# A block-sparse attention layer: the masks of far key blocks as rows of the scores' contraction

## Chip, cores and metric

The kernel runs on one core of a Trainium2 chip. The metric is the device time of one execution in microseconds, the median of several runs; a profile of one execution comes beside it.

## What is computed

Two sequences of 2048 tokens with 1024 features go through a layer norm, then through block-sparse attention with 32 query heads and 8 key/value heads of 32 features, and beside it through a dense layer with a routed low-rank adapter, which gates the attention's result. What the change touches is the mask of the attention (cut from the reference):

```python
nb = seq_len // BLOCK                       # BLOCK 64, LOCAL_BLOCKS 16, VERT_STRIDE 8
bmask = (kb <= qb) & ((qb - kb < LOCAL_BLOCKS) | ((kb + 1) % VERT_STRIDE == 0))
emask &= i[:, None] >= i[None, :]
...
scores = jnp.einsum('bqhd,bkhd->bhqk', q, k) * SM_SCALE
scores = jnp.where(mask[None, None], scores, jnp.finfo(scores.dtype).min)
probs = jax.nn.softmax(scores, axis=-1)
ctx = jnp.einsum('bhqk,bkhd->bqhd', probs, v).reshape(B, S, HIDDEN)
```

A query block sees the 16 latest key blocks and, of the older ones, every eighth ("vertical") block. There are 32 blocks in a sequence, so the key blocks that can be 16 or more blocks away from a query are the first 16 of them.

## The kernel before, in words

Four parts run one after the other: `project` (layer norm, queries, keys and values in an fp16 high and low half), `route` (the adapter's weights), `attend` and `finish` (output layer, gate).

`attend` works in 16 groups, a group being one key/value head of one sequence with its 4 query heads; a pass of its loop does two groups (slots 0 and 1 of `q_stack` and `k_stack`), 8 passes in all. The stacks hold three products of the halves as 96 contraction rows. Row 96 (`STACK`) carries the softmax shift: -max/SHIFT in `q_stack`, the constant SHIFT in `k_stack`, which POOL writes once with two memsets at the attention's start (L1204); PE, DVE and POOL wait for that through `set_up`.

A group has four chunks of 512 queries. There are two streams of work for PE:

- the **maxima**, by tile of 128 queries: `max_bank` (L1429) multiplies 96 rows of queries with keys into one of three PSUM banks, DVE takes the maximum (`take`, L1325). After a chunk's last bank DVE folds its partial maxima (`fold`: a reduction L1330 and a `tensor_scalar` L1333 that gives `shift`). Three banks later (after the last chunk of a group: at once) PE turns `shift` into a row (`max_row`, L1436), DVE casts it (L1340), and SP places it by four DMAs in row 96 of `q_stack`. This stream runs about a chunk ahead of the next.
- the **scores**, by unit of 128 keys and up to 512 queries: `scores` (L1450) contracts 97 rows, ACT exponentiates (L1282) into one of six buffers, PE multiplies with the values (L1461), POOL adds up to three units (L1240, L1244) and PE sums these over the keys (`sums`, L1485). When a chunk's sums are complete, DVE inverts them (L1378, L1381, L1384), POOL splits the context (L1219 to L1222). Twice in a pass, between the pieces of an inversion, DVE also subtracts the high half of an output weight, a 128x1024 `scalar_tensor_tensor` (`w_lo`, L1390).

Masks are added in PSUM by matmuls of their own with the identity as weights: `mask_q` and `mask_k` for the diagonal, `mask_late` for the far piece of a tile's maxima, `mask_early` for the far query blocks of a unit, with the number of these in `far`:

```python
if far:
    mms.append((dst[:, BLK * (n - far):BLK * n].rearrange("p (a w) -> p a w", w=BLK), ident_bf[:, :],
                mask_early[:, :].unsqueeze(1).to_broadcast([P, far, BLK])))
```

The order of all this is the same list on every engine. `attention_order` makes it when the program is built: it steps through a model of PE, ACT, DVE and POOL and picks at each step a bank, a row, a scores matmul, values or sums, whichever is ready and preferred. `work_of` gives the costs in columns; a unit's scores cost `27 * n + 27 * far`, plus 56 with a diagonal, and a bank with a mask 56 more.

In `route`, POOL's one instruction is an all-reduce (L964) that DVE's chain of small operations waits for (L983 to L1015); then PE turns the weights (L938, L943) and DVE makes `zstack` (L1020, L1024). SP loads the first group's stacks meanwhile (L372 to L377).

Of the kernel before, what the change touches and what calls it, by code (L numbers as in the profile page):

```python
# [13 lines left out]
P = 128  # L14
# [28 lines left out]
STACK = 3 * HD  # L43
ZROWS = 3 * RANK + 3
# [10 lines left out]
def is_vertical(block):  # L55
    return (block + 1) % VERT == 0


def max_banks(t):
# [97 lines left out]
def work_of(kind, item):  # L157
# [163 lines left out]
def mk_recurrent_d1(nc, x, w1, b_qk, b_v, w_out, b_out, b_ffn, adapter_out, limes, limes_t, rope, consts, out):  # L321
# [9 lines left out]
    with ExitStack() as whole:  # L331
# [9 lines left out]
        mask_early = keep("mask_early", [P, BLK], BF16)  # L341
        mask_late = keep("mask_late", [P, BLK], BF16)
# [5 lines left out]
        with ExitStack() as stage:  # L348
# [4 lines left out]
                    v_parts, ident32, ident16, ident_bf, pair_odd, mask_q, mask_k, mask_early, mask_late,  # L353
# [5 lines left out]

            q_stack = [for_attention(f"q_stack{i}", [STACK + 1, QH, S], F16) for i in range(2)]  # L360
            k_stack = [for_attention(f"k_stack{i}", [STACK + 1, S], F16) for i in range(2)]
            v_slot = [for_attention(f"v_slot{i}", [P, NT, HD], F32) for i in range(2)]
            qk_loaded = [in_attention.enter_context(nc.semaphore(f"qk_loaded{i}")) for i in range(2)]
# [15 lines left out]
            route(nc, limes, stages, both, ident32, pair_odd, zstack, load_group, banks)  # L379
        with ExitStack() as stage:  # L380
# [3 lines left out]
                   ident16, ident_bf, mask_q, mask_k, mask_early, mask_late, banks)  # L384
# [4 lines left out]
def project(nc, x, w1, b_qk, b_v, rope, consts, limes_t, adapter_out, b_ffn, q_parts, k_parts, xt_parts,  # L389
            v_parts, ident32, ident16, ident_bf, pair_odd, mask_q, mask_k, mask_early, mask_late,  # L390
# [7 lines left out]
    with ExitStack() as ctx:  # L398
# [275 lines left out]
        def _(dve):  # L674
# [41 lines left out]
            for dst, at, w in ((ident32, 0, P), (ident16, 0, P), (ident_bf, 0, P), (pair_odd, P, P),  # L716
                               (mask_q, 2 * P, P), (mask_k, 3 * P, P), (mask_early, 4 * P, BLK),
                               (mask_late, 4 * P + BLK, BLK)):
# [90 lines left out]
        def _(pe):  # L809
# [13 lines left out]
            pe.wait_ge(c_ready, 8)  # L823
# [56 lines left out]
def route(nc, limes, stages, both, ident32, pair_odd, zstack, load_group, banks):  # L880
# [3 lines left out]
    with ExitStack() as ctx:  # L884
# [21 lines left out]
        zp = sb("zp", [RANK, STEPS, TG], F32)  # L906

# [12 lines left out]
        zp_done = sem("zp_done")  # L920

# [39 lines left out]
        @block.gpsimd  # L961
        def _(pool):
            pool.wait_ge(reduced_tops, 1)
            nc.gpsimd.partition_all_reduce(top_all[:, :], tops[:, :], P, RMAX).then_inc(all_reduced, 1)  # L964

# [65 lines left out]
def attend(nc, ctx_parts, w_out, w_hi, w_lo, q_stack, k_stack, v_slot, qk_loaded, load_group,  # L1031
           ident16, ident_bf, mask_q, mask_k, mask_early, mask_late, banks):
# [14 lines left out]
    with ExitStack() as ctx:  # L1047
# [92 lines left out]
        def _(sp):  # L1140
# [14 lines left out]
            def place_row(r, k, n, c, slot):  # L1155
# [3 lines left out]
                for h in range(QH):  # L1159
                    sp.dma_start(q_stack[slot][STACK:STACK + 1, h, c * TG:(c + 1) * TG],  # L1160
# [147 lines left out]
        def _(dve):  # L1308
# [5 lines left out]
            dve.wait_ge(set_up, 5)  # L1314
# [79 lines left out]
        def _(pe):  # L1394
            pe.sem_inc(values_done, VAL0)
            pe.sem_inc(summed, ONE0)
            pe.wait_ge(set_up, 5)
# [9 lines left out]
            def max_bank(r, k, bank, slot):  # L1407
# [31 lines left out]
            def scores(r, k, s, u, h):  # L1439
# [6 lines left out]
                if far:  # L1446
# [301 lines left out]
```

## Time and profile before

| what | before |
|---|---|
| median of 3 runs | 3336.67 us (3331.5 to 3341.0) |
| profiled execution: span | 3337.4 us |
| PE busy | 3056.3 us, 92% of the span |
| DVE busy | 1909.6 us, 57% |
| POOL busy | 1605.9 us, 48% |
| ACT busy | 1298.9 us, 39% |

The page states no time of the profiled execution outside its span, so the span stands for that execution; it is 0.7 us above the median. The loop of the attention takes the largest part of it. Matmuls overlap: what one costs PE is read from the distance between the starts of two neighbours, while a group's mean is how long one is in flight. PEclk is the granted clock as a share of 2.4 GHz; the lower level, 1.2 GHz, reads 0.5 there.

### The profile page before, as it was taken

To read this page: it belongs to the slowest core of one execution; us is meant where nothing else is said; L and a number is where in the kernel's file an instruction comes from. 1 tells how busy PE (TensorE), PEld (TensorE's weight loads), DVE (VectorE), ACT (ScalarE), POOL (GpSimd) and SP (SyncE) were. 2 spreads that over 40 slices of the span, in tenths; PEclk is the share of its full clock that TensorE was granted. 3 is DMA by queue.
4 is the path that set the end of the run, shared out by engine and by line. 5 is a ranking of instruction groups with operands and counts; after the bars stand their busy time and mean duration, and the time that the engine had idled before them with its cause. 6 is when DMAs were issued, how large, how long until landed. Compare 5 with 4: busy or idle time off the path is not lost. (4 is left out here: it accounts for less than half of the span.)

```text
span 3337.4 us, 65182 instructions
## 1 busy us (share of the span) xinstructions
PE 3056.3 (92%) x21486; PEld 1366.1 (41%) x21486; DVE 1909.6 (57%) x3052; ACT 1298.9 (39%) x2870; POOL 1605.9 (48%) x682
## 2 busy tenths in 40 slices
PE   5999999589889889889889889999899799999999
PEld 3555555234334334334334333333333344444444
DVE  6566665577767767677677677677677311111111
ACT  3222222245556556556456456555555300000000
POOL 1222222147767767667667668678677411111111
PEclk9999999679989989889899899899999899999999
DMA  7222322222022022022022112202202323131320
GB/s 241 98 95 106 136 70 72 46 37 41 11 45 44 11 41 44 11 42 44 15 47 35 27 35 35 39 22 38 45 14 38 144 82 119 65 120 67 120 80 29
DMA packets 121603, 204.71 MB, mean 61 GB/s; under 512 B 13697, under 2 KB 87553, under 8 KB 117058
## 3 DMA queue, kind: packets, MB, share of 16 engines
q1 hardware_dynamic: 107458, 166.91, 19.5%
q10 hardware_dynamic: 13824, 33.56, 2.8%
q8 instruction: 197, 3.23, 0.4%
q14 instruction: 124, 1.02, 0.1%
HBM read 123.08 MB, written 77.07 MB: 60 GB/s over the span
## 5 line engine op out<-in xcount | busy, mean ns | idle before, releaser
L1325 DVE TENSOR_REDUCE partial<-bank 128x1 f32<-128x512 f32 (+4 forms) x1810 | 1117.9, 664 | 462.4 <-PE bank L1429 455.4
L1282 ACT ACTIVATE probs<-bank 128x512 f32<-128x512 f32 (+6 forms) x2368 | 1004.5, 487 | 849.2 <-PE bank L1450 838.5
L1240 POOL TENSOR_TENSOR added<-probs 128x2048 f32<-128x2048 f32 (+1 forms) x192 | 651.7, 3394 | 527.4 <-PE bank L1485 274.2
L1450 PE MATMUL bank<-q_stack,k_stack 97*128 97x512 f16 (+6 forms) x2368 | 683.8, 339 | 27.5 <-issue 21.7
L1429 PE MATMUL bank<-k_stack,q_stack 96*128 96x512 f16 (+4 forms) x2623 | 635.3, 326 | 51.0 <-DVE partial L1325 43.4
L1461 PE MATMUL bank<-probs,v_slot 128*32 128x512 f32 (+6 forms) x4736 | 519.1, 512 | 0.9
L1244 POOL TENSOR_TENSOR added<-added,probs 128x2048 f32<-128x2048 f32 (+1 forms) x144 | 495.1, 3438 | 20.6 <-ACT probs L1282 10.0
L1450 PEld LDWEIGHTS bank<-q_stack,k_stack 97*128 97x128 f16 x2368 | 219.3, 100 | 537.6 <-ACT probs L1282 246.4
L1645 DVE SCALAR_TENSOR_TENSOR dense<-bank,bias 128x512 f32<-128x512 f32 x64 | 44.3, 692 | 609.6 <-PE bank L1683 609.6
L1606 POOL TENSOR_TENSOR result<-gated,xres 128x512 f32<-128x512 f32 x64 | 80.7, 1262 | 617.9 <-DVE gated L1652 617.9
L588 POOL TENSOR_TENSOR rotated<-by_cos,by_sin 128x512 f32<-128x512 f32 x80 | 136.7, 1709 | 458.0 <-DVE by_sin L798 458.0
L1669 PE MATMUL bank<-w_hi,xt 128*128 128x512 f16 x1024 | 317.4, 381 | 21.4 <-DMA xt<-xt_parts 18.8
L1429 PEld LDWEIGHTS bank<-k_stack,q_stack 96*128 96x128 f16 x2623 | 209.8, 101 | 262.3 <-DVE partial L1325 98.0
L1683 PE MATMUL bank<-w_hi,ct 128*128 128x512 f16 x1024 | 314.2, 379 | 0.0
L1628 ACT ACTIVATE gate<-bank 128x512 f32<-128x512 f32 x64 | 38.2, 597 | 598.8 <-PE bank L1672 598.8
L873 PE MATMUL bank<-xt_hi,w_hi 128*128 128x512 f16 x640 | 243.5, 380 | 6.1 <-DVE natural_z L779 6.1
L873 PE MATMUL bank<-xt_lo,w_hi 128*128 128x512 f16 x640 | 243.3, 380 | 0.0
L873 PE MATMUL bank<-xt_hi,w_lo 128*128 128x512 f16 x640 | 243.3, 380 | 0.0
L1429 PE MATMUL bank<-mask_q,ident_bf 128*128 128x128 bf16 (+2 forms) x890 | 220.8, 248 | 0.0
L1450 PE MATMUL bank<-mask_k,ident_bf 128*128 128x128 bf16 x1024 | 216.8, 228 | 0.0
L1669 PE MATMUL bank<-w_lo,xt 128*128 128x512 f16 x512 | 195.1, 381 | 0.0
L1683 PE MATMUL bank<-w_lo,ct 128*128 128x512 f16 x512 | 193.9, 379 | 0.0
(142 smaller groups left out, 3134.8 us busy)
## 6 DMA issues: line engine op xcount, KB each, us to landing
q_stack<-q_parts SPq DMA_DIRECT2D x102, 256.0 KB, 8.9
xin<-x ACTq DMA_DIRECT2D x32, 512.0 KB, 6.5
xt<-xt_parts SPq DMA_DIRECT2D x16, 1024.0 KB, 7.3
ct<-ctx_parts SPq DMA_DIRECT2D x16, 1024.0 KB, 12.2
xres<-x SPq DMA_DIRECT2D x8, 2048.0 KB, 15.8
out<-result ACTq DMA_DIRECT2D x64, 256.0 KB, 2.0
xt_parts<-xt_hi SPq DMA_DIRECT2D x8, 1024.0 KB, 7.6
xt_parts<-xt_lo SPq DMA_DIRECT2D x8, 1024.0 KB, 11.0
```

Source lines behind the costliest of these rows:

```text
L588: nc.gpsimd.tensor_tensor(rotated[f % 2][:, :], by_cos[f % 2][:, :], by_sin[f % 2][:, :], ALU.add).then_inc(rotated_done, 1)
L873: mm = nc.tensor.matmul(dst[:, 0:width], stay, move, start=(k == 0 and m == 0), stop=(k == KC - 1 and m == 2))
L1240: nc.gpsimd.tensor_tensor(dst, of(members[0]), of(m), ALU.add).then_inc(units_added, 1)
L1244: nc.gpsimd.tensor_tensor(dst, dst, of(m), ALU.add).then_inc(units_added, 1)
L1282: nc.scalar.activation(probs[prob_slot(unit)][:, h, 0:BLK * n], SCOREB[k % SCORERING][:, 0:BLK * n], ACT.Exp, scale=SM_SCALE).then_inc(pro ...
L1325: nc.vector.tensor_reduce(dst, src, AX.X, ALU.max).then_inc(max_read, 1)
L1429: last = nc.tensor.matmul(o, a, b, start=(m == 0), stop=(m == len(mms) - 1), skip_group_check=True)
L1450: last = nc.tensor.matmul(o, a, b, start=(m == 0), stop=(m == len(mms) - 1), skip_group_check=True)
L1461: last = nc.tensor.matmul(CTXB[h * HD:(h + 1) * HD, at:at + BLK * n], v_slot[s][:, j, :], probs[prob_slot(unit)][:, h, 0:BLK * n], start=( ...
L1606: nc.gpsimd.tensor_tensor(result[n % 2][:, :], gated[n % 2][:, :], xres[s][:, t, half * PSUM_BANK:(half + 1) * PSUM_BANK], ALU.add).then_i ...
L1669: nc.tensor.matmul(GATEB[n % 4][:, :], xt[s][part][:, k, toks], w[:, KC + k, cols], start=(k == 0 and m == 0), stop=False)
L1683: last = nc.tensor.matmul(DENSEB[n % 4][:, :], ct[s][part][:, k, toks], w[:, k, cols], start=(k == 0 and m == 0), stop=(k == KC - 1 and m ...
```

## The change

The stacks grow from 97 to 112 rows. Rows 96 to 110 stand for key blocks 0 to 14: in `q_stack` row 96+j holds -60000 for queries from block j+16 on and 0 before, in `k_stack` it holds 60000 for the keys of block j unless j is vertical, and 0 elsewhere. The shift's row moves to 111. The max matmuls contract 111 rows and the scores 112, and both far masks, their two casts and the 672 matmuls with them go; the diagonal's masks stay. The patterns are made once: POOL writes them in `route` after the all-reduce (two memsets, five `affine_select`s, each waiting for those before it), and SP sends them into both slots by ten DMAs, whose landing SP awaits in `route` and PE at the start of `attend`. The two memsets of row 96 go. `work_of` no longer counts far masks.

```diff
+FAR = S // BLK - LOCAL
+SHIFT_ROW = STACK + FAR - 1
+MASKED = 60000.0
...
-        banks.append(dict(t=t, heads=list(range(QH)), pieces=pieces, seg=full,
-                          mask=None if is_vertical(oldest) else "late queries"))
+        banks.append(dict(t=t, heads=list(range(QH)), pieces=pieces, seg=full, mask=None))
...
-        return 27 * n + 27 * far + (56 if diagonal else 0), 54 * n + 60
+        return 27 * n + (56 if diagonal else 0), 54 * n + 60
...
             load_group(sp, 0, 0)
+            sp.wait_ge(far_steps, FAR_STEPS)
+            for i in range(2):
+                sp.dma_start(k_stack[i][STACK:STACK + FAR, :], far_k[:, :]).then_inc(rows_placed, 16)
+                for h in range(QH):
+                    sp.dma_start(q_stack[i][STACK:SHIFT_ROW, h, :], far_q[0:FAR - 1, :]).then_inc(rows_placed, 16)
+            sp.wait_ge(rows_placed, 2 * (1 + QH) * 16)
...
+            nc.gpsimd.memset(far_q[:, :], -MASKED).then_inc(far_steps, 1)
+            nc.gpsimd.memset(far_k[:, :], MASKED).then_inc(far_steps, 1)
+            pool.wait_ge(far_steps, 2)
+            nc.gpsimd.affine_select(far_q[:, :], far_q[:, :], [[1, S]], ALU.is_ge, 0.0, base=-BLK * LOCAL,
+                                    channel_multiplier=-BLK).then_inc(far_steps, 1)
...
-            for i in range(2):
-                nc.gpsimd.memset(k_stack[i][STACK:STACK + 1, :], SHIFT).then_inc(set_up, 1)
...
-                    mms.append((dst[:, at:at + width], q_stack[slot][0:STACK, h, t * P:(t + 1) * P],
-                                k_stack[slot][0:STACK, start:start + width]))
+                    mms.append((dst[:, at:at + width], q_stack[slot][0:SHIFT_ROW, h, t * P:(t + 1) * P],
+                                k_stack[slot][0:SHIFT_ROW, start:start + width]))
...
-                elif bank["mask"] == "late queries":
-                    mms.append((whole[:, :, 0:BLK], ident_bf[:, :],
-                                mask_late[:, :].unsqueeze(1).to_broadcast([P, QH, BLK])))
...
-                if far:
-                    mms.append((dst[:, BLK * (n - far):BLK * n].rearrange("p (a w) -> p a w", w=BLK), ident_bf[:, :],
-                                mask_early[:, :].unsqueeze(1).to_broadcast([P, far, BLK])))
```

With other costs the planner writes another list. It has the same 678 entries for a pass and the same lead before the loop, and differs from the entry 113 on. In the rows below L1460, L1467, L1478, L1489 and L1513 of the changed kernel are L1429, L1436, L1450, L1461 and L1485 of the one before.

DVE in a pass, at the second `w_lo`, which comes within the inversion of chunk 1 of the second group; the fold behind it is that of the group's chunk 3, whose row follows at once. Before:

```order
L1325 TENSOR_REDUCE partial<-bank 128x1
...
L1325 TENSOR_REDUCE partial<-bank 128x4
L1378 STREAM_TRANSPOSE turned_total<-total 128x512
...
L1390 SCALAR_TENSOR_TENSOR w_lo<-wst,w_hi 128x1024
...
L1330 TENSOR_REDUCE top<-partial 128x16
...
L1333 TENSOR_SCALAR shift<-top 128x16
...
L1340 CAST shift_row<-bank 16x128
```

and now, where `partial` are takes of banks, `top` and `shift` the fold, `compact` and `total` the rest of the inversion:

```order
L1411 STREAM_TRANSPOSE turned_total<-total 128x512
...
L1423 SCALAR_TENSOR_TENSOR w_lo<-wst,w_hi 128x1024
...
L1358 TENSOR_REDUCE partial<-bank 128x1
...
L1414 RECIPROCAL compact<-turned_total 128x16
...
L1417 STREAM_TRANSPOSE total<-compact 128x512
...
L1358 TENSOR_REDUCE partial<-bank 128x1
...
L1358 TENSOR_REDUCE partial<-bank 128x4
...
L1363 TENSOR_REDUCE top<-partial 128x16
...
L1366 TENSOR_SCALAR shift<-top 128x16
...
L1373 CAST shift_row<-bank 16x128
```

Before, the fold followed `w_lo` at once; now three takes and the rest of the inversion lie between the two.

PE between the last bank of chunk 1 of the next pass's first group (its first row here) and the row that follows its fold (`shift`). Before:

```order
L1429 MATMUL bank<-k_stack,q_stack 128x512
...
L1461 MATMUL bank<-probs,v_slot 32x512 x4
L1450 MATMUL bank<-q_stack,k_stack 128x512
...
L1450 MATMUL bank<-q_stack,k_stack 128x512
...
L1450 MATMUL bank<-q_stack,k_stack 128x64
...
L1429 MATMUL bank<-k_stack,q_stack 128x512
...
L1429 MATMUL bank<-k_stack,q_stack 128x512
...
L1485 MATMUL bank<-added,ones 32x512 x4
...
L1461 MATMUL bank<-probs,v_slot 32x512 x4
...
L1450 MATMUL bank<-q_stack,k_stack 128x64
...
L1436 MATMUL bank<-ident,shift 16x128
```

and now:

```order
L1460 MATMUL bank<-k_stack,q_stack 128x512
...
L1478 MATMUL bank<-q_stack,k_stack 128x512
...
L1460 MATMUL bank<-k_stack,q_stack 128x512
...
L1489 MATMUL bank<-probs,v_slot 32x512 x4
...
L1478 MATMUL bank<-q_stack,k_stack 128x512
...
L1478 MATMUL bank<-q_stack,k_stack 128x64
...
L1460 MATMUL bank<-k_stack,q_stack 128x512
...
L1460 MATMUL bank<-k_stack,q_stack 128x512
...
L1467 MATMUL bank<-ident,shift 16x128
...
L1513 MATMUL bank<-added,ones 32x512 x4
```

The sums, one values and three scores of 64 columns that stood ahead of the row now stand behind it; the three banks that have to pass before the row are still there.

POOL in `route`, from the branch into it to the attention's first instruction. Before:

```order
L961 UNCONDITIONAL_BRANCH
L964 ISA
L964 ISA top_all<-tops 128x2
L884 UNCONDITIONAL_BRANCH
L1201 UNCONDITIONAL_BRANCH
L1204 MEMSET k_stack 1x2048 x2
L1246 UNCONDITIONAL_BRANCH
```

and now:

```order
L976 UNCONDITIONAL_BRANCH
L979 ISA
L979 ISA top_all<-tops 128x2
L981 MEMSET far_q 16x2048
L982 MEMSET far_k 16x2048
L985 AFFINE_SELECT far_q<-far_q 16x2048
L988 AFFINE_SELECT far_k<-far_k 16x2048
L991 AFFINE_SELECT far_k<-far_k 16x2048
L994 AFFINE_SELECT far_k<-far_k 16x2048
L998 AFFINE_SELECT far_k<-far_k 16x2048
L887 UNCONDITIONAL_BRANCH
```

The memsets of the attention's start are gone, seven instructions stand behind the all-reduce (the `ISA` and the row after it).

## Rows read from the trace of the kernel before

**Rows 1.** Windows of all engines: the attention's loop (window, its length, then busy us per engine, granted clock, DMA share, GB/s).

```profile
688.30:2632.00 1943.70, 1759.73 (x15105) 731.69 (x15103) 1395.83 (x2163) 1083.92 (x2512) 1372.71 (x525) 0.93 0.18 33
```

**Rows 2.** Windows: one pass of the loop, and three stretches of it.

```profile
1421.10:1663.80 242.70, 220.25 (x1889) 91.61 (x1890) 174.38 (x270) 135.55 (x314) 172.48 (x67) 0.93 0.18 33
...
1487.00:1592.00 105.00, 104.03 (x955) 44.37 (x954) 80.17 (x136) 67.16 (x157) 78.82 (x30) 1.00 0.21 36
1592.00:1607.00 15.00, 8.04 (x57) 3.31 (x55) 10.85 (x11) 2.08 (x7) 14.84 (x6) 0.66 0.05 18
...
1640.00:1651.00 11.00, 9.11 (x71) 4.24 (x60) 7.94 (x12) 3.76 (x13) 7.14 (x3) 0.69 0.07 25
```

**Rows 3.** Waits of PE in that pass (us in total, times, longest us).

```profile
PE bank L1436 <- DVE shift L1333: 7.4, 2, 7.0
...
PE bank L1436 <- DVE partial L1325: 4.5, 2, 3.2
```

**Rows 4.** Groups of instructions by line and form on PE: the far masks.

```profile
L1450 PE MATMUL bank<-mask_early,ident_bf 128*128 128x64 bf16 x384 | 67.4, 205 | 0.0
...
L1450 PE MATMUL bank<-mask_early,ident_bf 128*128 128x128 bf16 x128 | 28.1, 220 | 0.0
L1429 PE MATMUL bank<-mask_late,ident_bf 128*128 128x256 bf16 x97 | 27.8, 287 | 0.0
...
L1450 PE MATMUL bank<-mask_early,ident_bf 128*128 128x512 bf16 x64 | 24.3, 380 | 0.0
```

**Rows 5.** Timeline of PE in three places of that pass (start us, us).

```profile
1505.10 0.38 PE L1450 MATMUL bank<-mask_early,ident_bf 128*128 128x512 bf16 x1
1505.32 0.38 PE L1450 MATMUL bank<-q_stack,k_stack 97*128 97x512 f16 x1
...
1528.20 0.20 PE L1450 MATMUL bank<-mask_early,ident_bf 128*128 128x64 bf16 x1
1528.23 0.19 PE L1450 MATMUL bank<-q_stack,k_stack 97*128 97x64 f16 x1
...
1529.78 0.27 PE L1429 MATMUL bank<-mask_late,ident_bf 128*128 128x256 bf16 x1
1529.90 0.30 PE L1450 MATMUL bank<-q_stack,k_stack 97*128 97x320 f16 x1
```

**Rows 6.** Timeline of the same pass round the second fold.

```profile
1590.42 4.43 DVE L1390 SCALAR_TENSOR_TENSOR w_lo<-wst,w_hi 128x1024 f32 x1
...
1593.72 5.49 POOL L1240 TENSOR_TENSOR added<-probs 128x2048 f32<-128x2048 f32 x1
...
1595.01 4.23 DVE L1333 TENSOR_SCALAR shift<-top 128x16 f16<-128x16 f32 x1
...
1599.39 0.27 PE L1436 MATMUL bank<-ident,shift 128*16 128x128 f16 x1 [6.96 <-DVE shift L1333]
```

**Rows 7.** Groups by form on DVE: the same subtraction in project.

```profile
L679 DVE SCALAR_TENSOR_TENSOR w_lo<-stages,w_hi 128x1024 f16<-128x1024 f32 x12 | 14.4, 1224 | 8.8 <-ACT w_hi L602 8.8
```

**Rows 8.** Timeline of the same pass before the next pass's row of chunk 1.

```profile
1637.29 4.53 POOL L1240 TENSOR_TENSOR added<-probs 128x2048 f32<-128x2048 f32 x1
...
1638.07 3.79 DVE L1333 TENSOR_SCALAR shift<-top 128x16 f16<-128x16 f32 x1
...
1642.58 0.22 PE L1436 MATMUL bank<-ident,shift 128*16 128x128 f16 x1 [1.37 <-DVE partial L1325]
```

**Rows 9.** Timeline of route and the attention's first matmul.

```profile
618.11 0.37 POOL L964 PARTITION_ALL_REDUCE top_all<-tops  x1 [14.59 <-issue]
...
630.87 9.91 PE L938 MATMUL bank<-ident,weights 128*8 128x128 f32 x64 [17.72 <-DVE weights L1015]
...
654.32 3.54 POOL L1204 MEMSET k_stack<- 1x2048 f16 x2 [35.84 <-POOLq L884]
...
657.92 0.61 PE L1429 MATMUL bank<-k_stack,q_stack 96*128 96x128 f16 x4 [5.96 <-POOL k_stack L1204]
```

**Rows 10.** Costliest groups of the page: weight loads of the max matmuls.

```profile
L1429 PEld LDWEIGHTS bank<-k_stack,q_stack 96*128 96x128 f16 x2623 | 209.8, 101 | 262.3 <-DVE partial L1325 98.0
```

More of the change, by code:

```diff
@@ L56, in is_vertical @@
     return (block + 1) % VERT == 0
+assert is_vertical(FAR - 1), "the last of these key blocks needs no row, which the shift takes"
 def max_banks(t):
@@ L340, in mk_recurrent_d1 @@
         mask_k = keep("mask_k", [P, P], BF16)
-        mask_early = keep("mask_early", [P, BLK], BF16)
-        mask_late = keep("mask_late", [P, BLK], BF16)
         zstack = keep("zstack", [P, B * S], F16)
@@ L358, in for_attention @@
                 return in_attention.enter_context(nc.sbuf_tensor(name, shape, dt, side="right"))
-            q_stack = [for_attention(f"q_stack{i}", [STACK + 1, QH, S], F16) for i in range(2)]
-            k_stack = [for_attention(f"k_stack{i}", [STACK + 1, S], F16) for i in range(2)]
+            q_stack = [for_attention(f"q_stack{i}", [STACK + FAR, QH, S], F16) for i in range(2)]
+            k_stack = [for_attention(f"k_stack{i}", [STACK + FAR, S], F16) for i in range(2)]
             v_slot = [for_attention(f"v_slot{i}", [P, NT, HD], F32) for i in range(2)]
+            rows_placed = in_attention.enter_context(nc.semaphore("rows_placed"))
             qk_loaded = [in_attention.enter_context(nc.semaphore(f"qk_loaded{i}")) for i in range(2)]
@@ L377, in load_group @@
                 eng.dma_start(v_slot[slot][:, :, :].rearrange("p t d -> p (t d)"), v_parts[n, slot]).then_inc(qk_loaded[slot], 16)
-            route(nc, limes, stages, both, ident32, pair_odd, zstack, load_group, banks)
+            route(nc, limes, stages, both, ident32, pair_odd, zstack, load_group, q_stack, k_stack, rows_placed, banks)
         with ExitStack() as stage:
@@ L822, in _ @@
             pe.sem_inc(projected, PROJ0)
-            pe.wait_ge(c_ready, 8)
+            pe.wait_ge(c_ready, 6)
             for k in range(KC):
@@ L877, in _, with route @@
             for_all_steps(pe, body)
-def route(nc, limes, stages, both, ident32, pair_odd, zstack, load_group, banks):
+def route(nc, limes, stages, both, ident32, pair_odd, zstack, load_group, q_stack, k_stack, rows_placed, banks):
     NTOK = B * NT
@@ L906, in route @@
         zp = sb("zp", [RANK, STEPS, TG], F32)
+        far_q = sb("far_q", [FAR, S], F16)
+        far_k = sb("far_k", [FAR, S], F16)
         loaded = sem("loaded")
@@ L920, in route @@
         zp_done = sem("zp_done")
+        far_steps = sem("far_steps")
+        FAR_STEPS = 7
         block = ctx.enter_context(nc.Block())
@@ L964, in _ @@
             nc.gpsimd.partition_all_reduce(top_all[:, :], tops[:, :], P, RMAX).then_inc(all_reduced, 1)
+            nc.gpsimd.memset(far_q[:, :], -MASKED).then_inc(far_steps, 1)
[3 more added lines that the diff above has]
+                                    channel_multiplier=-BLK).then_inc(far_steps, 1)
+            nc.gpsimd.affine_select(far_k[:, :], far_k[:, :], [[1, S]], ALU.is_ge, 0.0, base=0,
+                                    channel_multiplier=-BLK).then_inc(far_steps, 1)
+            pool.wait_ge(far_steps, 4)
+            nc.gpsimd.affine_select(far_k[:, :], far_k[:, :], [[-1, S]], ALU.is_ge, 0.0, base=BLK - 1,
+                                    channel_multiplier=BLK).then_inc(far_steps, 1)
+            pool.wait_ge(far_steps, 5)
+            nc.gpsimd.affine_select(far_k[:, :], far_k[:, :], [[0, S]], ALU.not_equal, 0.0, base=-(VERT - 1),
+                                    channel_multiplier=1).then_inc(far_steps, 1)
+            pool.wait_ge(far_steps, 6)
+            nc.gpsimd.affine_select(far_k[:, :], far_k[:, :], [[0, S]], ALU.not_equal, SHIFT, base=-(FAR - 1),
+                                    channel_multiplier=1).then_inc(far_steps, 1)
         @block.vector
@@ L1031, in attend @@
 def attend(nc, ctx_parts, w_out, w_hi, w_lo, q_stack, k_stack, v_slot, qk_loaded, load_group,
-           ident16, ident_bf, mask_q, mask_k, mask_early, mask_late, banks):
+           ident16, ident_bf, mask_q, mask_k, rows_placed, banks):
     order, lead = attention_order()
@@ L1313, in _ @@
             dve.sem_inc(wst_lo, ONE0)
-            dve.wait_ge(set_up, 5)
+            dve.wait_ge(set_up, 3)
             def take(r, k, bank, slot):
@@ L1396, in _ @@
             pe.sem_inc(summed, ONE0)
-            pe.wait_ge(set_up, 5)
+            pe.wait_ge(set_up, 3)
+            pe.wait_ge(rows_placed, 2 * (1 + QH) * 16)
             def wait_max_bank(r, k):
```

11 lines of the change are left out of this document (5 added, 6 removed).

## The prediction, made before the changed kernel ran

> **What bounds the kernel now.** I looked first at busy time by part. The loop of the attention takes 1943.70 us of the 3337.4 us span, and PE is busy for 1759.73 of it, against 1395.83 for DVE, 1372.71 for POOL and 1083.92 for ACT [rows 1]. All far masks of consequence lie there. One pass of the loop reads alike: 242.70 us, PE 220.25, granted clock 0.93 on the mean [rows 2]. The reader should see two things in its stretches. Where nothing disturbs it, PE is full and at the upper level: 104.03 of 105.00 us at 1.00. Where PE has waited, it works on at a lower mean: 0.66 over the 15 us from 1592, 0.69 over the 11 us from 1640. So PE's own work sets the pace, and each stall costs more than its length.
>
> The waits of PE name the stalls: two for a `shift` (7.4 us together), two for a row's bank that DVE has not taken (4.5 us) [rows 3]. The timeline shows why DVE is late. A fold's `tensor_scalar` of 128x16 elements lasts 4.23 us; it ends at 1599.24, when POOL's addition, begun at 1593.72, ends at 1599.21. The `w_lo` before it lasts 4.43 us [rows 6], where the same subtraction takes 1.224 us in the first part of the kernel [rows 7]. Forty microseconds on it is the same: an addition 1637.29 to 1641.82, the fold's operation 1638.07 to 1641.86 [rows 8]. These two forms on DVE do not go on while POOL adds. Whether a fold is late thus hangs on whether POOL starts an addition just before it, and that is set by the order of the work.
>
> **Removed: the masks.** Costs go by the distance between starts, since a mean of 205 ns is time in flight. A mask of 64 columns costs 0.03 us (1528.20 to 1528.23), one of 256 columns 0.12 (1529.78 to 1529.90), one of 512 columns 0.22 (1505.10 to 1505.32) [rows 5]; one of 128 columns I put between, at 0.06 by its columns. With the counts [rows 4]: 384 x 0.03 = 11.5, 128 x 0.06 = 7.7, 97 x 0.12 = 11.6, 64 x 0.22 = 14.1; sum **-45 us**, all on PE, which is the bound. What of it falls in stretches at the lower level counts double there. The mean clock of 0.93 says that about a seventh of a pass is at half speed (0.07 lost of 0.5), half of which I take for waiting: 45/14 gives another **-3 us**. The two casts in the first part are not waited for by a stage's end that I can see: nothing.
>
> **Added rows.** The max matmuls contract 111 rows in place of 96, the scores 112 in place of 97. A 512-column matmul over 128 rows and one over 97 rows both lie 0.22 us from the next [rows 5], so rows cost nothing: 0. On the other side, a rule speaks against the change; it is the fourth rival.
>
> **Route.** Removed: the wait for the two memsets; they start at 654.32, last 3.54 us, and the first matmul follows at 657.92 [rows 9]. Up to -3 us. Added: on POOL, two memsets, by that row 1.8 us each, and five selects over 2048 columns, of which no row tells. Near rows bound one: 1.8 us (a memset of as many columns) and 4.53 us (an addition of as many, [rows 8]). That is 3.6 + 9 = 12.6 to 3.6 + 22.7 = 26.3 us, from 618.5 to 631 or 645, in a POOL that stands idle for 35.84 us before 654.32 [rows 9]. The ten DMAs and their landing must be done by then; at the late end some 9 us are left for them. So POOL and SP are covered, and the cover ends if a select takes over 5 us. But DVE's chain from 618.5 to 630.87, for which PE waits, runs beside POOL's new work, and some of its operations are of the forms that stood still beside additions. At best they slip between: -3 in all. At worst the chain ends with POOL's work, 14 us late: +11. I take **+5**, for half of the chain held.
>
> **Moved: the order.** The planner's costs change, so the list does. Durations don't move with it, but the places of folds, `w_lo` and additions to one another do, in each of 8 passes. I went through the places where PE waits and wrote down, by the rows' durations, how long DVE has between the last bank of a chunk and the moment when PE reaches the row:
> - the second `w_lo`: before, it and the fold are held one after the other, 4.43 + 4.23 us, and PE waits 6.96 us [rows 6]. Now three takes and the inversion's rest lie between, PE has work then, but the fold is still held: about 5.9, **-1 a pass**.
> - the row of the next pass's chunk 1: before, PE is ready at 1642.58 - 1.37 = 1641.21, which is 3.1 us after the fold's operation starts. That start is 0.78 us after an addition's, so it is held, and the row follows 0.72 us behind its end [rows 8]. The sums, values and scores that now stand behind the row are about 2.1 us of PE's work by my count, so PE is ready 1 us after the fold's start. A free operation (0.2 us) and the 0.72 just fit; a held one of 3.79 and the 0.72 make it 3.5 us late, 2.1 more than now. The loss of clock round this stall, 0.31 of 11 us, is 3.4 us [rows 2]. Free: -1.4 and two short waits of 0.5 behind it, and -3.4, **-5.3 a pass**; held: **+2 a pass**. By my count of POOL's additions in the new list it is free with 0.65.
> - the row of the second group's chunk 1: by the same count the time from the chunk's last bank to the row falls from 5.2 to 2.6 us, and an addition may now begin at the fold. Free: 0. Held: 3.5 of waiting, as above, and 3.4 of clock: **+6.9 a pass**. Held with 0.4.
> - other rows, by chunk: 0 to +2.7, +0.3 and +0.5, and the first `w_lo` +0.2; together **+2**. The longer stall for a row's bank, 3.2 us [rows 3], stays.
>
> Fixed parts: -1 + 2 = +1 a pass. With one of the two uncertain places held and the other free the pass changes by 1 + 6.9 - 5.3 = +2.6 or 1 + 2 = +3: about +2.8, in 8 passes **+22 us**.
>
> Sum: -45 - 3 + 0 + 5 + 22 = -21 us from 3337.4, so **3316 us**. The span of the profiled run is 0.7 us above the median, which is nothing here. Something like 0.3%, 10 us, is the least that a measurement of this kernel can tell from no change.
>
> **Rivals.**
> 1. *Both folds free*: the stall at the next pass's chunk 1 goes and none comes: (1 - 5.3) x 8 = -34. -45 - 3 + 5 - 34 = -77: **3260 us**. For it: both places are nearer to free than to held. Against: in the rows that I read folds were held twice out of two.
> 2. *Both held* (slower): POOL's addition starts before both folds, (1 + 6.9 + 2) x 8 = +79; -48 + 5 + 79 = +36: **3373 us**. The place is the fold of chunk 1 in either group; it decides from where an addition starts less than some 2.5 us after the chunk's last bank, since DVE gets to the fold no sooner. For it: additions take 4.5 us each and keep POOL busy for 172.48 of 242.70 us [rows 2].
> 3. *The saved time becomes waiting*: PE reaches ACT's or POOL's results earlier, and waits 45 us in all. Against it: ACT is busy for 135.55 of 242.70 us, DVE for 174.38 [rows 2], and PE waits little for ACT. About **3337 us**.
> 4. *Wider contraction hides its weight loads less*: if each of the 2623 max matmuls waited for its load of 0.101 us [rows 10], that would be 265 us on top of the forecast, **3581 us**. Against it: masks over 128 rows and scores over 97 start 0.03 us apart at 64 columns, each with a load of its own [rows 5]. The Trainium skill ("TensorE: Matmul & The Clock Gate", Part 3, The mechanism) says that a weight load overlaps running matmuls only if it goes to another group of rows. By that rule a max matmul, which leaves one of four groups of 32 rows free with 96 rows and none with 111, would give this rival's time; the trace disagrees, as full-height loads there already cost no distance.
> 5. *Route holds DVE for all of POOL's work*, with selects dearer than an addition: 15 us more than I took, **3331 us**.
>
> **How the numbers follow.** One place held, my forecast: 0.42. Both free 0.33, both held 0.13, saved time lost 0.07, route 0.03, loads 0.02. The forecast's own range is 3300 to 3335 (the ends of route, and the +2.7 of the other rows). The range of 8 in 10 takes in rival 1 with 10 us for its bounds, and rivals 3 and 5 with some 13 above: 3250 to 3350; both held and the loads are left out. Faster by over 0.3%: 0.33 + 0.33 (the better part of the forecast) = 0.66. Within 0.3%: 0.07 + 0.03 + 0.07 of the forecast = 0.17. Slower: 0.13 + 0.02 + 0.02 = 0.17.
>
> **What the changed profile would show.** The mask groups gone from PE and about 45 us less between starts; 0.22 us still between 512-column max matmuls. The wait for k_stack gone ahead of the attention, and POOL's work in route ending before 645. In a pass, the second `w_lo` and its fold apart; a `tensor_scalar` of 0.2 us at chunk 1 where it is free, of about 4 us where held, and PE waiting for `shift` accordingly. I am wrong if a 64-column mask was free (then the pass loses no PE time), if steps of max matmuls grow, or if new long waits stand at rows other than those named.

## The result and the profile after

The changed kernel takes **3282.74 us** (3281.44 to 3284.2, 4 runs) against 3334.86 us for the kernel before beside it: a ratio of 0.9839, 95% interval 0.9825 to 0.9853, 52 us faster. The forecast was 3316 us. Its sign was right and its range (3250 to 3350) holds the time, but its size was not: 21 us were forecast and 52 measured.

The page of the changed kernel, span and busy times of all engines:

```profile
span 3279.7 us, 63852 instructions
...
PE 2992.5 (91%) x20813; PEld 1324.4 (40%) x20813; DVE 1847.7 (56%) x3050; ACT 1292.8 (39%) x2870; POOL 1622.1 (49%) x687
```

PE lost 63.8 us of busy time against the table of before and the span lost 57.7 us (one execution each). One pass of the attention's loop, as in [rows 2]:

```profile
1401.29:1636.75 235.46, 213.20 (x1804) 86.58 (x1805) 165.82 (x270) 134.73 (x314) 172.86 (x67) 0.93 0.18 34
```

A pass takes 235.46 us, 7.2 us less than the 242.70 of before. PE's busy time fell by 7.05 us, to 213.20. What is left of the pass, PE's idle time, is 22.3 us as it was (242.70 - 220.25 = 22.4). So the stalls did not shrink in sum, but they are not the same stalls. Waits of PE over the whole changed kernel (in total, times, longest), of which [rows 3] show one pass of before:

```profile
PE bank L1467 <- DVE shift L1366: 37.1, 8, 4.6
PE bank L1467 <- DVE partial L1358: 36.1, 26, 3.2
...
PE bank L1478 <- ACT probs L1315: 18.0, 32, 0.8
...
PE bank L1489 <- ACT probs L1315: 9.4, 32, 0.4
```

And two of these in the whole kernel before:

```profile
PE bank L1436 <- DVE shift L1333: 59.5, 16, 7.0
...
PE bank L1450 <- ACT probs L1282: 3.6, 8, 0.5
```

Of the waits for `shift`, 16 of up to 7.0 us have become 8 of up to 4.6; PE now waits 64 times for ACT, 27.4 us in all, in waits under 1 us (8 times and 3.6 us before). The place of [rows 6] in the changed kernel, the second `w_lo` and the fold of chunk 3:

```profile
1569.01 4.53 POOL L1277 TENSOR_TENSOR added<-added,probs 128x2048 f32<-128x2048 f32 x1
...
1570.59 4.04 DVE L1423 SCALAR_TENSOR_TENSOR w_lo<-wst,w_hi 128x1024 f32 x1
...
1573.50 5.48 POOL L1273 TENSOR_TENSOR added<-probs 128x2048 f32<-128x2048 f32 x1
...
1577.59 1.43 DVE L1366 TENSOR_SCALAR shift<-top 128x16 f16<-128x16 f32 x1
...
1579.16 0.26 PE L1467 MATMUL bank<-ident,shift 128*16 128x128 f16 x1 [4.64 <-DVE shift L1366]
```

`w_lo` ends 1.09 us after POOL's addition (1574.63 against 1573.54), which is about its own length, so it waited for that end and then ran. The fold's `tensor_scalar` is held from 1577.59 to 1579.02, where the next addition ends (1578.98), and PE waits 4.64 us. The place of [rows 8], the row of the next pass's chunk 1, has no wait any more, and the row of the second group's chunk 1 has none either. In these two folds, of the second group's chunk 1 and then of the next pass's, the `tensor_scalar` now starts just ahead of an addition:

```profile
1505.50 0.38 DVE L1366 TENSOR_SCALAR shift<-top 128x16 f16<-128x16 f32 x1
1505.80 4.54 POOL L1273 TENSOR_TENSOR added<-probs 128x2048 f32<-128x2048 f32 x1
...
1616.16 0.59 DVE L1366 TENSOR_SCALAR shift<-top 128x16 f16<-128x16 f32 x1
1616.67 4.54 POOL L1273 TENSOR_TENSOR added<-probs 128x2048 f32<-128x2048 f32 x1
```

It takes 0.38 and 0.59 us, where the second took 3.79 us in [rows 8], and starts 0.30 and 0.51 us ahead of the addition. Both folds are as good as free, by a narrow margin. Round the second of them the granted clock is now 1.00, where the stretch of [rows 2] round this row read 0.69:

```profile
1615.00:1626.00 11.00, 10.63 (x100) 4.20 (x101) 8.91 (x17) 6.98 (x21) 10.84 (x5) 1.00 0.08 27
```

Over the whole kernel the fold's `tensor_scalar` before, and then the two forms on DVE in the changed kernel:

```profile
L1333 DVE TENSOR_SCALAR shift<-top 128x16 f16<-128x16 f32 x66 | 124.9, 1893 | 2.3
...
L1423 DVE SCALAR_TENSOR_TENSOR w_lo<-wst,w_hi 128x1024 f32 x16 | 68.9, 4303 | 0.0
L1366 DVE TENSOR_SCALAR shift<-top 128x16 f16<-128x16 f32 x66 | 67.6, 1024 | 2.3
```

Route, answering to [rows 9]: all-reduce, the first of DVE's operations in the chain, the last select, PE's first matmul behind the chain, and the first of the attention.

```profile
619.15 0.37 POOL L979 PARTITION_ALL_REDUCE top_all<-tops  x1 [16.33 <-issue]
...
619.55 1.67 DVE L1018 TENSOR_SCALAR top_all<-top_all 128x2 f32<-128x2 f32 x1 [5.72 <-POOL top_all L979]
...
631.14 1.88 POOL L998 TENSOR_SCALAR_AFFINE_SELECT far_k<-far_k 16x2048 f16<-16x2048 f16 x1
...
638.66 9.07 PE L953 MATMUL bank<-ident,weights 128*8 128x128 f32 x64 [25.56 <-DVE weights L1050]
...
660.98 0.61 PE L1460 MATMUL bank<-k_stack,q_stack 111*128 111x128 f16 x4 [4.58 <-DVE ones L1344]
```

The same operation of DVE in the kernel before:

```profile
618.51 0.17 DVE L983 TENSOR_SCALAR top_all<-top_all 128x2 f32<-128x2 f32 x1 [4.63 <-POOL top_all L964]
```

The five selects take 1.88 to 2.05 us each. DVE's `tensor_scalar` of 128x2 elements takes 1.67 us in place of 0.17, beside a memset that lasts from 619.40 to 621.19, and the chain takes 19.1 us from the all-reduce's end to PE (12.4 us before, [rows 9]). The attention begins at 660.98 in place of 657.92; the all-reduce already came 1.04 us later, so that 2.0 us are route's.

### The profile page after: what moved, and what is told of

Its sections match the earlier page's. It is cut to its first block and busy times, and to the rows that moved or that the text cites. A ratio compares the mean times of both kernels' runs of the same rounds, so it can differ in the third digit from the quotient of the medians.

```text
span 3279.7 us, 63852 instructions
## 1 busy us (share of the span) xinstructions
PE 2992.5 (91%) x20813; PEld 1324.4 (40%) x20813; DVE 1847.7 (56%) x3050; ACT 1292.8 (39%) x2870; POOL 1622.1 (49%) x687
## 5 line engine op out<-in xcount | busy, mean ns | idle before, releaser
L1273 POOL TENSOR_TENSOR added<-probs 128x2048 f32<-128x2048 f32 (+1 forms) x192 | 659.9, 3437 | 510.2 <-ACT probs L1315 270.9
L1478 PE MATMUL bank<-q_stack,k_stack 112*128 112x512 f16 (+6 forms) x2368 | 670.5, 337 | 40.1 <-issue 22.1
L1460 PE MATMUL bank<-k_stack,q_stack 111*128 111x512 f16 (+4 forms) x2623 | 626.3, 325 | 51.3 <-DVE partial L1358 44.6
L1489 PE MATMUL bank<-probs,v_slot 128*32 128x512 f32 (+6 forms) x4736 | 512.6, 506 | 10.1 <-ACT probs L1315 9.4
L1478 PEld LDWEIGHTS bank<-q_stack,k_stack 112*128 112x128 f16 x2368 | 209.1, 100 | 552.5 <-ACT probs L1315 311.7
L1460 PEld LDWEIGHTS bank<-k_stack,q_stack 111*128 111x128 f16 x2623 | 208.9, 102 | 234.5 <-DVE partial L1358 93.7
L1460 PE MATMUL bank<-mask_q,ident_bf 128*128 128x128 bf16 (+2 forms) x890 | 218.6, 246 | 0.0
L1478 PE MATMUL bank<-mask_k,ident_bf 128*128 128x128 bf16 x1024 | 217.0, 228 | 0.0
```

The lines of the kernel that those rows point to most:

```text
L1273: nc.gpsimd.tensor_tensor(dst, of(members[0]), of(m), ALU.add).then_inc(units_added, 1)
L1460: last = nc.tensor.matmul(o, a, b, start=(m == 0), stop=(m == len(mms) - 1), skip_group_check=True)
L1478: last = nc.tensor.matmul(o, a, b, start=(m == 0), stop=(m == len(mms) - 1), skip_group_check=True)
L1489: last = nc.tensor.matmul(CTXB[h * HD:(h + 1) * HD, at:at + BLK * n], v_slot[s][:, j, :], probs[prob_slot(unit)][:, h, 0:BLK * n], start=( ...
```

## The experiments

Ratios are to the kernel before, which ran beside each (medians of 3335 to 3338 us), with 95% intervals. One table first:

| kernel | median us | ratio |
|---|---|---|
| changed kernel | 3282.74 | 0.9839 (0.9825 to 0.9853) |
| e1_old_order: rows, list of before | 3307.46 | 0.9914 (0.9899 to 0.9929) |
| e2_new_order: mask matmuls, new list | 3312.50 | 0.9928 (0.9913 to 0.9943) |
| e3_rows96 | 3282.79 | 0.9837 (0.9822 to 0.9852) |
| e4_route | 3276.86 | 0.9819 (0.9806 to 0.9833) |
| e5_fold | 3193.47 | 0.9573 (0.9557 to 0.9589) |
| e6_w_lo | 3254.27 | 0.9756 (0.9740 to 0.9772) |
| e7_thin_adds | 3157.81 | 0.9469 (0.9454 to 0.9485) |
| e8_all | 3104.72 | 0.9305 (0.9289 to 0.9320) |
| e9_all_but_rows | 3150.91 | 0.9455 (0.9432 to 0.9477) |
| e10_all_old_order | 3081.61 | 0.9237 (0.9218 to 0.9256) |

### Rows and list apart

The change has two halves that can be had singly. e1 keeps the rows, and its planner counts the far masks as before:

```diff
-        return 27 * n + (56 if diagonal else 0), 54 * n + 60
+        return 27 * n + 27 * far + (56 if diagonal else 0), 54 * n + 60
```

(and 56 again for a bank that had a late mask), which gives the list of before entry for entry.

> The change with the planner's costs of before, so with the list of before (masks as rows, no far-mask matmuls, old order). Theory A, the masks pay and the order changes nothing in sum: PE's work falls by 5.8 us a pass and its idle time stays near 22 us a pass, total about 3280 to 3290 us, like the changed kernel. Theory B, in the old list the folds are still held by POOL's additions, so PE only arrives earlier at the same held rows: the waits at the rows of chunk 3 (6.96 us) and of the next pass's chunk 1 (1.4 us) grow by about 1 us each, and half of the masks' time comes back as waiting: about 3300 to 3315 us.

Measured: 3307.46 us, 0.9914, in theory B's range. One pass of it, and PE's waits for `shift`:

```profile
1409.85:1648.61 238.76, 215.28 (x1805) 86.93 (x1805) 174.29 (x270) 134.54 (x314) 172.05 (x67) 0.92 0.18 34
```

```profile
PE bank L1468 <- DVE shift L1367: 60.9, 16, 7.0
```

The pass is 3.9 us shorter than in [rows 2], and PE's idle time grew from 22.4 to 23.5 us. PE waits for `shift` as in the kernel before, 16 times, 60.9 us. The row of chunk 3 waits 6.98 us here (6.96 before) and that of the next pass's chunk 1 1.51 us (1.37): not 1 us more each, as theory B had it, but the granted clock of the pass is also lower, 0.92.

e2 is the other half, the kernel before with the masks' costs taken out of `work_of` and nothing else.

> The kernel before with the list of the changed one (far masks still matmuls of their own, their cost left out of the planner). Theory A: PE's work as before, 206 us a pass, idle near 22 us a pass, total within 8 us of the kernel before (3327 to 3342 us). Theory B: the new list alone takes the stall at the next pass's chunk 1 and a part of that at chunk 3 away, 2 to 4 us a pass with the clock: about 3305 to 3320 us.

Measured: 3312.50 us, 0.9928: the new list pays alone, 24 us, though its masks cost what they did.

```profile
1411.80:1651.35 239.55, 217.76 (x1889) 91.25 (x1889) 165.80 (x270) 135.62 (x314) 173.14 (x67) 0.93 0.19 34
```

```profile
PE bank L1436 <- DVE shift L1333: 36.4, 8, 4.5
...
PE bank L1450 <- ACT probs L1282: 15.3, 33, 0.8
```

The waits for `shift` are 8 and 36.4 us, as in the changed kernel, and those for ACT are there too. Idle time is 21.8 us a pass, 0.6 less than in [rows 2], and the busy time 2.5 us less for the same matmuls: PE works less of the pass at the lower of its two levels (2.4 and 1.2 GHz). The mean granted clock of the profiled execution is 0.949 against 0.943. So most of what the list gives comes as clock. (The 206 us of theory A stand in no row of this case; PE's busy time in the pass before is 220.25 us.) The halves add up: 0.86% and 0.72% make 1.58%, and the change took 1.61%.

### Rows of the contraction

```diff
-                        mms.append((dst[:, at:at + width], q_stack[slot][0:SHIFT_ROW, h, t * P:(t + 1) * P],
-                                    k_stack[slot][0:SHIFT_ROW, start:start + width]))
+                        mms.append((dst[:, at:at + width], q_stack[slot][0:STACK, h, t * P:(t + 1) * P],
+                                    k_stack[slot][0:STACK, start:start + width]))
```

> The changed kernel with max matmuls that contract 96 rows again, so that the far mask is left out of the maxima (the shift is then a maximum over more keys); the scores keep 112 rows. If rows of a contraction cost nothing: within 3 us of the changed kernel, steps of 0.22 us between 512-column matmuls in both. If 111 rows cost weight-load time: faster by up to 0.1 us for each of 2623 matmuls, some 3020 us.

Measured: 3282.79 us, the changed kernel's time within 0.1 us. Starts of PE's max matmuls with 96 rows, and in the changed kernel with 111:

```profile
1446.43 0.38 PE L1460 MATMUL bank<-k_stack,q_stack 96*128 96x512 f16 x1
1446.65 0.22 PE L1460 MATMUL bank<-mask_q,ident_bf 128*128 128x128 bf16 x1
```

```profile
1443.88 0.38 PE L1460 MATMUL bank<-k_stack,q_stack 111*128 111x512 f16 x1
1444.09 0.22 PE L1460 MATMUL bank<-mask_q,ident_bf 128*128 128x128 bf16 x1
```

The mask follows its 512-column matmul after 0.22 us with 96 rows and 0.21 with 111. The rows are free, and the rival of the weight loads falls.

### Route

```diff
+            pool.wait_ge(weighted, 1)
             nc.gpsimd.memset(far_q[:, :], -MASKED).then_inc(far_steps, 1)
```

> The changed kernel with POOL's two memsets and five selects in route behind the end of DVE's chain (POOL waits for the weights). Theory, DVE's chain (18.5 us from 619.5 to 638.5, against 12.2 us before) is held by POOL's work: it falls back to 12 to 13 us, the first matmul of the attention comes 4 to 6 us sooner (655 to 657), total 3277 to 3279 us. Rival, the landing of the ten DMAs then sets the start: POOL ends near 645, the DMAs near 654 to 656, no gain over 2 us.

Measured: 3276.86 us, 6 us under the changed kernel; the intervals of the two ratios overlap, but the trace shows where the gain lies. The all-reduce, PE's first matmul behind DVE's chain, POOL's last select, the first matmul of the attention:

```profile
617.74 0.37 POOL L979 PARTITION_ALL_REDUCE top_all<-tops  x1 [14.36 <-issue]
...
630.51 8.45 PE L953 MATMUL bank<-ident,weights 128*8 128x128 f32 x64 [16.89 <-DVE weights L1051]
...
641.82 2.15 POOL L999 TENSOR_SCALAR_AFFINE_SELECT far_k<-far_k 16x2048 f16<-16x2048 f16 x1
...
654.70 0.61 PE L1461 MATMUL bank<-k_stack,q_stack 111*128 111x128 f16 x4 [6.42 <-DVE ones L1345]
```

The chain takes 12.4 us again from the all-reduce's end, and the attention begins at 654.70, 6.3 us sooner. Of these, 1.4 us lie ahead of the all-reduce; from its end the attention begins after 36.6 us in place of 41.5 (40.9 to 43.3 in the other kernels that have route as in the changed one). POOL's work ends at 643.97 and the DMAs still land in time. So DVE's chain was held by POOL's memsets and selects.

### What the holds cost

The list acts through the folds and `w_lo` that are held. The next four kernels take these away, one by one and together. e5 takes the `tensor_scalar` out of the fold:

```diff
-                nc.vector.tensor_reduce(top[slot][:, c, :], partial[slot][:, c, :, :].rearrange("p s n -> p n s"),
-                                        AX.X, ALU.max).then_inc(folded, 1)
-                dve.wait_ge(folded, r * 2 * NCH + n + 1)
-                nc.vector.tensor_scalar(shift[slot][:, c, :], top[slot][:, c, :], -1.0 / SHIFT, None,
-                                        ALU.mult).then_inc(shift_done, 1)
+                nc.vector.tensor_reduce(shift[slot][:, c, :], partial[slot][:, c, :, :].rearrange("p s n -> p n s"),
+                                        AX.X, ALU.max).then_inc(shift_done, 1)
...
-                nc.tensor.matmul(MAXB[k % MAXRING][0:QH * TILES, 0:P], shift[slot][:, c, :], ident16[:, :], start=True,
+                nc.tensor.matmul(MAXB[k % MAXRING][0:QH * TILES, 0:P], shift[slot][:, c, :], minus[:, :], start=True,
```

with `minus`, the identity times -1/SHIFT, made once.

> The changed kernel without the fold's tensor_scalar: DVE's maximum over the partial maxima is written in fp16 at once, and the row's matmul goes against an identity times -1/SHIFT in place of the identity. Theory, PE waits at the rows since this operation stands still while POOL adds (4.17 us at the first group's chunk 2, 1.43 at the second's chunk 3): the 3.18 us wait for that row's bank and the 0.33 behind it go, the 4.64 us one shrinks by 1.4 us or more, and with up to 3 us of clock a pass falls by 5 to 8 us, total 3220 to 3245 us. Rival, DVE is late by its takes of banks, not by this operation (0.17 us of work): under 10 us in all, 3270 to 3283 us.

Measured: 3193.47 us, 89 us under the changed kernel, more than the theory's 38 to 63.

```profile
1531.66 4.06 DVE L1420 SCALAR_TENSOR_TENSOR w_lo<-wst,w_hi 128x1024 f32 x1
...
1534.60 5.49 POOL L1272 TENSOR_TENSOR added<-probs 128x2048 f32<-128x2048 f32 x1
...
1538.44 0.21 DVE L1363 TENSOR_REDUCE shift<-partial 128x16 f16<-128x48 f32 x1
...
1538.79 0.27 PE L1464 MATMUL bank<-minus,shift 128*16 128x128 f16 x1 [3.19 <-DVE shift L1363]
```

```profile
1372.37:1596.38 224.01, 207.55 (x1805) 85.14 (x1805) 157.29 (x262) 134.73 (x314) 173.09 (x67) 0.96 0.19 36
```

The fold is one `tensor_reduce` of 0.21 us, beside an addition that runs on. The 3.18 us wait at chunk 2 is gone, the one at chunk 3 is 3.19 us and stands behind a `w_lo` of 4.06 us. Idle time fell by 5.8 us a pass, and the pass by 11.5: the other half is the clock, 0.96 in place of 0.93.

e6 moves `w_lo` ahead, 4 banks behind the context of the first group's chunk 1 and 7 behind that of the second's, where POOL was idle:

```diff
+                    if o[0] == "context" and o[1] * NCH + o[2] in (1, 5):
+                        pending = o[1] * 3 + 4
+                    if o[0] == "bank" and pending:
+                        pending -= 1
+                        if pending == 0:
...
-                        if piece == 0 and q in (1, 5):
```

> The changed kernel with both w_lo subtractions of a pass moved ahead in DVE's order, to stretches in which POOL was idle in the changed kernel's trace (9.26 us before the first, 3.98 us before the second). Theory, the length of 4.0 to 4.6 us is waiting for POOL's addition: they take 1.2 us there, the 3.7 us wait for a bank goes, the 4.64 us wait at chunk 3 of the second group falls under 2 us, and with the clock a pass falls by 6 to 12 us: 3185 to 3235 us. Rival, the subtraction is slow for what it is (another form and wst just written by a DMA) and stays at 4 us or more: within 15 us of the changed kernel.

Measured: 3254.27 us, 28 us under the changed kernel, where 48 to 98 had been expected. The mechanism held and the price did not. The second `w_lo` and the fold of chunk 3:

```profile
1550.42 1.21 DVE L1428 SCALAR_TENSOR_TENSOR w_lo<-wst,w_hi 128x1024 f32 x1
...
1562.21 4.50 POOL L1273 TENSOR_TENSOR added<-probs 128x2048 f32<-128x2048 f32 x1
1562.28 4.46 DVE L1366 TENSOR_SCALAR shift<-top 128x16 f16<-128x16 f32 x1
...
1566.88 0.26 PE L1472 MATMUL bank<-ident,shift 128*16 128x128 f16 x1 [3.68 <-DVE shift L1366]
```

`w_lo` takes 1.21 us now, the same as in [rows 7]; the long form was waiting. But DVE, no longer held there, comes to the fold earlier, 0.07 us after the next addition starts, and the fold is held for 4.46 us: PE's wait at chunk 3 is 3.68 us (4.64 before), and a new one of 2.4 us stands at the first group's chunk 3. One hold taken away made another.

e7 leaves out most of the sums to see what the additions' length does:

```diff
                 m, start, width = steps[j]
+                width = BLK
```

> The changed kernel with POOL's additions cut to 64 of the up to 512 columns of each head (the sums are then of part of the probabilities; the buffers are filled with ones at the start). POOL's busy time in a pass falls from 173 to some 60 us. Theory: w_lo takes 1.2 us and each fold's tensor_scalar 0.2 us in nearly all passes, PE's idle time falls from 22 to under 12 us a pass, and with it the time at the lower clock: 3110 to 3180 us. Rival: they keep 4 us without long additions, so the length has another cause, and the time stays over 3250 us.

Measured: 3157.81 us, in the theory's range.

```profile
L1371 DVE TENSOR_SCALAR shift<-top 128x16 f16<-128x16 f32 x66 | 37.0, 561 | 2.3
...
L1428 DVE SCALAR_TENSOR_TENSOR w_lo<-wst,w_hi 128x1024 f32 x16 | 22.3, 1396 | 0.0
```

```profile
1353.16:1572.92 219.76, 205.94 (x1805) 84.50 (x1805) 155.97 (x270) 134.56 (x314) 60.76 (x67) 0.97 0.20 37
```

`w_lo` takes 1.40 us on the mean (4.30 in the changed kernel), the fold's `tensor_scalar` 0.56 (1.02). POOL is busy for 60.76 us of the pass and PE idle for 13.8, where under 12 had been expected. So the holds are additions; with their length 125 us go. A smaller part of these may be sums that come sooner, which this kernel does not tell apart: PE's waits for POOL's sums were 14.2 us in the changed kernel.

e8 has the edits of e4, e5 and e6.

> The changed kernel with three edits together: fold without its tensor_scalar, w_lo in POOL's idle stretches, and POOL's work of route behind DVE's chain. Theory: the gains add up where each wait had its own cause, 6 us from route, 5 to 8 and 6 to 12 us a pass: 3120 to 3200 us, with PE idle under 14 us a pass. Rival: the waits of PE for ACT and for the sums, which stand behind those for DVE, take their place: 3210 to 3250 us.

Measured: 3104.72 us, 0.9305, a little under the theory's range: more than e4 (6), e5 (89) and e6 (28) together, since in e5 and e6 the hold that stayed kept the other's gain.

```profile
1333.10:1545.96 212.86, 203.04 (x1805) 83.67 (x1805) 151.40 (x262) 134.53 (x314) 171.64 (x67) 0.99 0.20 38
```

```profile
L1426 DVE SCALAR_TENSOR_TENSOR w_lo<-wst,w_hi 128x1024 f32 x16 | 23.6, 1478 | 0.0
...
L1364 DVE TENSOR_REDUCE shift<-partial 128x16 f16<-128x48 f32 x66 | 13.4, 203 | 2.0
```

PE is idle for 9.8 us a pass and the granted clock is 0.99. Together the edits beat the shorter additions of e7, with all of the sums.

### The change where nothing is held

e9 is e8 without the change: far masks as matmuls again, 97 rows, the attention's memsets, with e8's list, fold and `w_lo`.

> The kernel e8_all without the change itself: far masks as matmuls of their own again and 97-row stacks, with the changed list, the fold without its tensor_scalar and w_lo in POOL's idle stretches. It tells what the rows are worth where hardly anything is held. Theory, the masks' price is their distance between starts, 45 us, and little is lost or won beside it (few stalls, clock near 1): 3146 to 3156 us, 42 to 50 us over e8_all. Rival, the masks' time partly fills waits for ACT and the sums that e8_all shows (10 us idle a pass): 3115 to 3135 us.

Measured: 3150.91 us, 46.2 us over e8.

```profile
1350.13:1569.03 218.90, 209.67 (x1889) 88.62 (x1889) 151.56 (x262) 135.25 (x314) 171.59 (x67) 0.98 0.20 37
```

A pass takes 218.90 us against 212.86, PE 209.67 against 203.04, and idle time is 9.2 against 9.8 us. The whole attention, from its first matmul at 656.22 us in both kernels to the end of its last, takes 1786.00 us against 1741.15, 44.9 us more. This is the masks' price, and it is what the distances between starts said (45 us).

e10 is e8 with the list of before (`w_lo` 9 banks behind the second context, by that list's idle stretch of POOL).

> The kernel e8_all with the list of before. Theory, the list matters by which folds and w_lo stand beside additions alone: without these holds it is within 15 us of e8_all, 3100 to 3120 us, where with them the two lists lay 25 us apart. Rival, the new list is better in itself (PE's work or waits for ACT): 3122 to 3135 us.

Measured: **3081.61 us**, 0.9237 of the kernel before, the fastest kernel here. Neither theory: the list of before is 23 us better than the new one, once nothing is held.

```profile
1324.12:1535.56 211.44, 205.55 (x1805) 84.27 (x1805) 151.75 (x262) 134.18 (x314) 171.62 (x67) 0.98 0.21 38
```

```profile
PE bank L1482 <- ACT probs L1316: 6.0, 8, 0.7
...
PE bank L1493 <- ACT probs L1316: 1.5, 8, 0.2
```

PE is idle for 5.9 us a pass. It waits 16 times for ACT, 7.5 us in the kernel, against 27.4 us in e8 as in the changed kernel: these short waits belong to the new list. Not all of the 3.9 us of idle time that e10 saves a pass is gained: its granted clock is a little lower, 0.98 against 0.99, and PE is busy for 2.5 us more, 205.55 against 203.04. With the holds in place the new list won by 25 us (e1 against the changed kernel) since fewer folds met an addition (the fold's `tensor_scalar` falls from 124.9 us to 67.6 in all); without them it loses by 23.

## Why the prediction was right and wrong

- **PE bounds, masks -45 - 3 us: mis-sized in this kernel.** The price itself was right: where next to nothing is held, the masks cost 46.2 us (e9 against e8). But while folds are held, they bring some 30 us in either list: 29.7 in the list of before (e1) and 29.8 in the new one (e2 to the changed kernel), what route takes included. PE's busy time fell by 5.0 and 4.6 us a pass, where it falls by 6.6 from e9 to e8, and its idle time grew by 1.1 and 0.5 us. So the term was some 15 us too large, even with route's 2 us added back, and the -3 us for the lower level was not there.
- **Rows cost nothing**: right (e3, 0.1 us). The fourth rival is refuted; the rule of the Trainium skill ("TensorE: Matmul & The Clock Gate", Part 3, The mechanism), by which a load overlaps only matmuls on other groups of rows, shows no cost here between 96 and 111 rows.
- **Route +5 us**: +3.1 us measured at the first matmul of the attention, of which 2.0 are route's, by the mechanism named: the selects took 1.88 to 2.05 us, near the cheap end, and DVE's chain was 6.7 us longer (19.1 against 12.4 us; e4 gives 5 to 6 back).
- **Order +22 us: this step failed**, and its sign with it. Alone the new list gives -24 us (e2), and beside the rows -25 (the changed kernel against e1). The term was 1 + 6.9 - 5.3 or 1 + 2 a pass. The 6.9 us at the second group's chunk 1, 55 us in 8 passes, never came: both folds were free, as in the first rival, ahead of the addition by 0.30 and 0.51 us. Of the fixed +1 the part on `w_lo` was mis-sized: 4.64 us of waiting where I had written 5.9. Against that stood what I had not followed at all: 64 waits for ACT, 27.4 us in the kernel where before had 3.6. They fill the idle time that the shorter waits for `shift` gave back, and what the list gained is mainly clock: busy time makes 2.5 of the 3.15 us that e2 takes from a pass. The first rival's -34 us for the order was some 10 too much.
- **The lower clock level** was priced from the one stretch around each stall. That was right in kind: e5 took 5.8 us of idle time from a pass and 11.5 us of the pass. But the level does not follow the sum of idle time: e10 idles less than e8 at a lower clock.
- **Third rival**, saved time that becomes waiting: in part. Of the masks' 45 us a third came back while folds were held, as idle time and at a lower clock (first point). That the sum of idle time is the same before and after, 22.4 and 22.3 us a pass, has another reason: the list's new waits for ACT stand in place of its old ones for `shift`.

The order was off by 47 us (+22 against -25) and the masks by some 15 the other way, so that the sum was off by 31 only. That the range holds the time is thus in part luck.

The error in the order was one of method: a count of whether two operations on different engines meet within a microsecond is a coin's toss at each place, and I made the likeliest case from one held and one free. By my own counts each place was free with 0.6 or more, and the margin turned out to be half a microsecond or less.

What stays open: from the attention's last matmul to the end, where nothing was changed, the profiled execution took 707.7 us before and 704.0 in the changed kernel. This is hardly scatter, as the three kernels with far masks as matmuls (before, e2, e9) have 706.5 to 708.3 us there and the nine others 703.8 to 705.6; the cause was not looked for. It means that some 4 of the 52 us lie outside the attention. That DVE's hold is a lock on shared ports, as the Trainium skill has it ("SBUF — State Buffer", SBUF: two separate sides), agrees with the held operations shown here (the fold's end lies within 0.1 us of an addition's end; `w_lo` takes 1.40 us with e7's shorter additions), but no run here tells a port from another cause.

## What to carry to other kernels

Price a removed matmul by the distance between starts, and then ask what else the edit moves: where a planner sets the order from costs, changing a cost is a second change, and it should be run by itself. Before judging an order, look for small operations on DVE whose length varies with POOL's work (0.2 us or 4.2 us for the same 128x16 elements); to write them in a form that is not held, or to put them where POOL is idle, was worth more than three times the change under study (178 us, e8, some 6 of them from route). And a fix of one hold can make another: fix them together.

## What was not expected of the hardware

- A `tensor_reduce` with fp16 output from SBUF runs its 0.20 us beside POOL's additions, where a `tensor_scalar` of 16 elements a partition waits for their end (e5: mean 0.20 us of 66, against 1.02 us).
- POOL's memsets and selects hold DVE as well, on 16 partitions: a `tensor_scalar` of 128x2 elements took 1.67 us beside a memset (0.17 before), while operations with an input from PSUM (0.48 us) and reductions (0.42 us) in the same chain kept their length.
- The hold goes both ways: an addition of 4.53 us takes 5.48 us when it starts while `w_lo` runs.
- PE's stalls at rows and banks, of 3.2 to 4.6 us, cost about their length again in clock: e8, which no longer has them, is idle for 12.4 us a pass less than the changed kernel and 22.6 us shorter, at 0.99 in place of 0.93. Idle time alone does not set the clock: e10 is idle for 3.9 us a pass less than e8, at 0.98.
